# Stacking the split q and k rows of an attention kernel with wider transfers, ordered by dimension and part

## The chip, the cores and the metric

The kernel runs on one core of a Trainium2 chip. The metric is device time in microseconds of one execution. The profiled execution has a span of its own, from which all rows below come.

## The reference

One transformer block over x of shape (16, 256, 128) in float32: modulated layer norm, attention with 16 heads of dimension 8 and rotary embedding, gated residual, a second modulated layer norm, and a mixture of 8 experts of which each token takes 2.

```
q, k, v = proj(h); q, k = rope(q), rope(k)                 # (B, 16 heads, 256, 8)
scores = q @ k.T / sqrt(8), causal                         # softmax with the row maximum taken off
out = softmax(scores) @ v ; x = x + ga * (out @ Wo.T + b)
probs = softmax(h2 @ router.T); top 2, weights renormalised
x = x + gb * sum_k w_k * (gelu(h2 @ w_fc[e_k] + b_fc) @ w_proj[e_k] + b_proj)
```

## The kernel before

The program is written by hand for each engine: every engine has its own instruction stream and semaphores join them. It has two stages. The first goes over the 16 batch elements in 18 software-pipelined steps (`emit(s)`, s.t from -2 to 17); in step t the scores of batch t are computed, q, k and v of batch t+1 are prepared, and output projection, second norm and router of batch t-2 are done. The second stage (from about 841 us) is a loop over 78 tiles of 128 sorted rows, each with one expert.

Each step is cut into 12 units n = 0..11; a group g is four heads and has three units. In unit n the PE stream issues, in this order: `scores(u, d)`, the transposed scores for exp, of a unit seven behind (so n = 7 is the first unit of group 0, n = 10 of group 1, n = 1 of group 2 and n = 4 of group 3); `weigh`, the product with v (L1411, at n = 2, 5, 8, 11); the `fill` entries of `USES` (transposes and projections through two PSUM banks); and `scores_for_max(n)` (L1354, L1361), whose maxima DVE reduces (L1143).

The row maximum is subtracted within the score product. q and k are split into a high and a low float32r part, and q·k = qh·kh + qh·kl + ql·kh is one product over stacked rows. Each of the four heads of a group (w = 0..3) has 32 of the 128 partitions: 24 for 8 dimensions by 3 parts (`PARTS`), and two for the negative maximum in two parts, which meet rows of ones in k. `k_diag` (four blocks, one per head, zero elsewhere) and `q_stack` are two-fold buffered. [...]

- DVE makes `low` (L1090) at n = 6 of step t, after POOL has made `roped` and ACT `high`. `stack_rows` on SP waits for it and for the last score product of batch t-1, and then issues 24 transfers of 8 destination partitions (L495 for k, L498 for q, 32 KB each) and 2 that set the maxima rows of q to zero (L500). `scores_for_max(0)` of the next step waits for all 26 (`STACKED`).
- The maxima of group g are negated and split by DVE into `shifts`, turned by one PE transpose (`sh0` at n = 4, `sh1` at 7, `sh2` at 10, `sh3` at 1 of the next step; L1394), copied out by ACT (L796) and written to `q_stack` by `shift_rows(g)` on SP with 4 transfers of 4 partitions (L482). `scores` of that group's first unit waits for them.

SP issues everything in one order: the input x of three batches ahead, the x for the residual and the gate row, `shift_rows(3, -1)`, `shift_rows(0, 0)`, `stack_rows()`, `shift_rows(1, 0)`, `shift_rows(2, 0)`, and in steps 1 to 3 the weights and the fill of the sorted buffer (`sorted_dram` from `blank_s`, L523).

In step 12 DVE also builds the routing of the first 10 batches at n = 9, ahead of the values of v (L1100); in steps 13 to 17 POOL scatters rows to the sorted buffer (L609) between its causal selects (L650), up to six at n = 9.

Of the kernel before, what the change touches and what calls it, by code (L numbers as in the profile page):

```python
# [22 lines left out]
F32 = mybir.dt.float32  # L23
F32R = mybir.dt.float32r
# [9 lines left out]
P = 128  # L34
# [3 lines left out]
PARTS = 3 * DK  # L38
# [147 lines left out]
STACKED = 16 * (4 * 6 + 2)  # L186
SHIFTED = 16 * 4
# [18 lines left out]
def block_program(nc, x, c_t, wmod, wqkv, bqkv, wo, bo, router, w_fc, b_fc, w_proj, b_proj,  # L206
                  cos, sin, ident, causal, route, places, blank, out):
    with ExitStack() as ctx:
# [175 lines left out]
        qk_mm rot_mm v_mm qk_turned rot_turned roped_done high_done low_done stacked v_done  # L384
# [48 lines left out]
        def _(sp):  # L433
# [10 lines left out]
            def emit(s):  # L444
# [5 lines left out]
                if s.t == -2:  # L450

                    sp.wait_ge(S["zeroed"], 8)
                    for n in range(2):
                        for w in range(4):
                            sp.dma_start(k_diag[n][ROWS * w + PARTS:ROWS * w + PARTS + 2, :, w, :].bitcast(F32),
                                         rows[:].rearrange("p n r -> p (n r)")[0:2, 0:GROUPS * T].rearrange("p (g t) -> p g t", g=GROUPS)
                                         ).then_inc(S["ones_in"], 16)
# [17 lines left out]
                def shift_rows(g, d):  # L475

                    if s.has(d):
                        s.wait(sp, S["shift_out"], d, 4, g + 1)
                        for part in range(2):
                            for a in range(TILES):  # L480
                                at = (a * 2 + part) * 4
                                sp.dma_start(part_rows(q_stack[(s.t + d) % 2], part)[:, g, a * P:(a + 1) * P],  # L482
                                             shift_t[g % 2][at:at + 4, :].bitcast(F32)).then_inc(S["shift_in"], 16)

                def stack_rows():

                    if not s.has(1):
                        return
                    s.hold(sp, S["low_done"], 1, 1, 1, S["sp_passed"])
                    s.hold(sp, S["score_mm"], -1, UNITS, UNITS, S["sp_passed"])  # L490
                    n = (s.t + 1) % 2
                    for w in range(4):
                        for j, part in enumerate((high, low, high)):
                            at = ROWS * w + DK * j
                            sp.dma_start(k_diag[n][at:at + DK, :, w, :].bitcast(F32), part[ROWS * w:ROWS * (w + 1), 1, :].bitcast(F32)).then_inc(S["stacked"], 16)  # L495
                        for j, part in enumerate((high, high, low)):
                            at = ROWS * w + DK * j
                            sp.dma_start(q_stack[n][at:at + DK, :, :].bitcast(F32), part[ROWS * w:ROWS * (w + 1), 0, :].bitcast(F32)).then_inc(S["stacked"], 16)  # L498
                    for part in range(2):
                        sp.dma_start(part_rows(q_stack[n], part), zero_row[:].bitcast(F32).rearrange("p (o t) -> p o t", o=1).broadcast_to([4, GROUPS, T])  # L500
                                     ).then_inc(S["stacked"], 16)
# [353 lines left out]
        def _(dve):  # L855
# [218 lines left out]
            def emit(s):  # L1074
# [18 lines left out]
                def values():  # L1093
# [3 lines left out]
                    if s.t < 1:  # L1097
                        dve.wait_ge(S["zeroed"], 11)
# [459 lines left out]
```

## Time and profile before

| | |
|---|---|
| median of 3 runs | 1055.33 us (1054.72 to 1063.53) |
| profiled execution | 1062.45 us, span 1059.5 us |
| mean granted TensorE clock | 0.751 of full |
| PE busy | 573.3 us (54% of the span) |
| DVE busy | 420.6 us (40%) |
| POOL busy | 333.5 us (31%) |
| ACT busy | 306.9 us (29%) |

Busy times leave out the issue of transfers, which is SP's whole work here; SP shows only in the chain of work and in the timeline, as SPq. No engine is busy for more than 54% of the span, so what matters is who waits for whom in a step of the first stage, some 48 us long.

### The profile page before, as it was taken

Reading aid. Unit: us, or ns where it says so; the run is one execution under the profiler, and the core shown is the slowest. Engines: PE = TensorE matmul, PEld = TensorE weight load, DVE = VectorE, ACT = ScalarE, POOL = GpSimd, SP = SyncE. Lnnn points to the kernel's source line nnn. Section 1 sums busy time; section 2 is a strip of 40 time slices with the busy share of each in tenths; the row PEclk is TensorE's granted clock in tenths of the full one; section 3 lists DMA queues with packets and bytes.
Section 4 is the critical chain, followed back from the end, with each engine's and each line's share of the span. In section 5 each row is a group of like instructions: output and inputs, shape, how many; then the busy total and the mean of one; then the engine's idle time right before and its main releaser. Section 6 shows DMA issues by size and latency. Waiting matters only on the chain.

```text
span 1059.5 us, 14160 instructions
## 1 busy us (share of the span) xinstructions
PE 573.3 (54%) x3912; PEld 435.5 (41%) x3912; DVE 420.6 (40%) x1180; ACT 306.9 (29%) x859; POOL 333.5 (31%) x437
## 2 busy tenths in 40 slices
PE   2145273640337364544537373644538787789990
PEld 1133242430224242333424242433425587779990
DVE  3142151511225151524335252734324356445773
ACT  0012131310113121222213131212213366567770
POOL 5011131300112130302122131326346544775663
PEclk9666686865557676776768686766767699999995
DMA  2101042239710101010000011011111111332433
GB/s 70 42 27 32 32 114 76 85 75 132 71 39 21 43 14 38 18 34 26 26 31 21 32 28 44 18 41 47 32 52 37 52 38 49 75 72 79 119 111 100
DMA packets 70907, 55.42 MB, mean 52 GB/s; under 512 B 10842, under 2 KB 65187, under 8 KB 70736
## 3 DMA queue, kind: packets, MB, share of 16 engines
q1 hardware_dynamic: 66320, 46.45, 18.8%
q0 software_dynamic: 4544, 8.47, 2.4%
q8 instruction: 18, 0.29, 0.1%
q14 instruction: 25, 0.20, 0.1%
HBM read 25.40 MB, written 16.69 MB: 40 GB/s over the span
## 4 chain that ended last, share of the span: by engine, by line
SPq 32%; PE 28%; DVE 13%; issue 12%; DMA 7%; POOL 5%; ACT 1%; DVEq 1%; POOLq 0%; ACTq 0%
SPq L495 11%; SPq L498 11%; SPq L449 4%; PE ps_pv L1411 3%; PE ps_sc L1285 3%; DMA q_stacks<-shift_t 3%; PE misc L1456 3%; DVE maxima L1143 3%; SPq L482 3%; PE ps_max L1361 3%; PE ps_sc L1382 3%; POOL sorted_rows L609 3%; PE misc L1426 2%; DMA results<-after_k 2%; PE ps_pv L1292 2%
## 5 line engine op out<-in xcount | busy, mean ns | idle before, releaser
L1143 DVE TENSOR_REDUCE maxima<-ps_max 128x2 f32<-128x512 f32 (+1 forms) x192 | 132.6, 691 | 496.4 <-PE ps_max L1363 430.8
L781 ACT ACTIVATE probs<-ps_sc 128x512 f32<-128x512 f32 x192 | 114.6, 597 | 534.6 <-PE ps_sc L1382 418.9
L1382 PE MATMUL ps_sc<-q_stacks,k_diags 128*128 128x256 f32 x256 | 87.6, 435 | 285.1 <-DMA q_stacks<-shift_t 285.1
L650 POOL TENSOR_SCALAR_AFFINE_SELECT probs<-probs 128x512 f32<-128x512 f32 x128 | 84.4, 664 | 392.4 <-ACT probs L781 392.2
L1382 PEld LDWEIGHTS ps_sc<-q_stacks,k_diags 128*128 128x128 f32 x256 | 60.2, 271 | 293.5 <-DMA q_stacks<-shift_t 251.8
L618 POOL DMA_INDIRECT results<-after_k x78 | 79.6, 1021 | 65.2 <-DVE after_k L942 52.4
L747 ACT ACTIVATE after_k<-ps_sc,after_k 128x128 f32<-128x128 f32 x312 | 98.5, 373 | 1.5 <-PE ps_sc L1285 1.2
L1285 PE MATMUL ps_sc<-x_in,after_k 128*128 128x128 f32 x624 | 87.7, 285 | 5.3 <-DVE after_k L934 4.8
L1361 PE MATMUL ps_max<-k_diags,q_stacks 128*128 128x512 f32 x128 | 84.2, 659 | 0.0
L1285 PEld LDWEIGHTS ps_sc<-x_in,after_k 128*128 128x128 f32 x624 | 78.0, 197 | 8.8 <-issue 7.3
L1411 PE MATMUL ps_pv<-probs,v_wides 128*32 128x256 f32 (+1 forms) x1024 | 75.7, 430 | 1.8 <-POOL probs L650 1.7
L609 POOL DMA_INDIRECT sorted_rows<-rows,slots x64 | 63.6, 994 | 18.0 <-issue 14.4
L933 DVE COPY after_k<-wfc_s 128x644 f32 x78 | 43.6, 559 | 31.0 <-issue 30.9
L1386 PE MATMUL ps_sc<-q_stacks,k_diags 128*128 128x128 f32 x256 | 50.1, 327 | 0.0
L658 POOL TENSOR_TENSOR roped<-turned_a,turned_b 128x512 f32<-128x512 f32 x16 | 20.3, 1271 | 84.4 <-DVE turned_b L1083 84.4
L1411 PEld LDWEIGHTS ps_pv<-probs,v_wides 128*32 128x32 f32 x1024 | 32.5, 135 | 34.1 <-issue 22.0
L1363 PE MATMUL ps_max<-mask_b,ident_b 128*128 128x256 bf16 x128 | 45.6, 356 | 0.0
L1354 PE MATMUL ps_max<-k_diags,q_stacks 128*128 128x512 f32 x64 | 35.9, 560 | 17.0 <-DMA q_stacks<-zero_row 17.0
L1386 PEld LDWEIGHTS ps_sc<-q_stacks,k_diags 128*128 128x128 f32 x256 | 43.9, 242 | 0.6 <-issue 0.6
L1292 PE MATMUL ps_max<-after_k 128*128 128x128 f32 x312 | 42.6, 281 | 0.6 <-DVE after_k L942 0.6
L1292 PE MATMUL ps_pv<-after_k 128*128 128x128 f32 x312 | 41.9, 277 | 0.9 <-ACT after_k L747 0.9
L1456 PE MATMUL misc<-h_t,wqk_s 128*128 128x256 f32 x128 | 39.8, 441 | 0.7 <-ACT h_t L813 0.7
(145 smaller groups left out, 935.2 us busy)
## 6 DMA issues: line engine op xcount, KB each, us to landing
sorted_rows<-blank_s SPq DMA_DIRECT2D x1, 5070.0 KB, 50.7
after_k<-sorted_rows SPq DMA_DIRECT2D x78, 65.0 KB, 2.0
k_diags<-high SPq DMA_DIRECT2D x128, 32.0 KB
q_stacks<-high SPq DMA_DIRECT2D x128, 32.0 KB
q_stacks<-shift_t SPq DMA_DIRECT2D x256, 2.0 KB
gate_now<-gate_rows SPq DMA_DIRECT2D x16, 256.0 KB, 3.6
x_in<-in_x SPq DMA_DIRECT2D x16, 128.0 KB, 2.2
k_diags<-low SPq DMA_DIRECT2D x64, 32.0 KB
```

The source lines that it names most:

```text
L495: sp.dma_start(k_diag[n][at:at + DK, :, w, :].bitcast(F32), part[ROWS * w:ROWS * (w + 1), 1, :].bitcast(F32)).then_inc(S["stacked"], 16)
L498: sp.dma_start(q_stack[n][at:at + DK, :, :].bitcast(F32), part[ROWS * w:ROWS * (w + 1), 0, :].bitcast(F32)).then_inc(S["stacked"], 16)
L609: nc.gpsimd.indirect_dma_start(sorted_dram, bass.IndirectOffsetOnAxis(ap=slots[:, k, n:n + 1], axis=0), rows[:, n, :], None).then_inc(S[si ...
L747: nc.scalar.activation(act[u % 2][:, hc, :], ps_sc[u % 2][:, hc * P:(hc + 1) * P], ACT.Gelu_apprx_tanh, bias=staged[u % 3][:, HID + hc:HID ...
L781: nc.scalar.activation(probs[:, g % 2, c], ps_sc[u % 2][:], ACT.Exp, scale=SCALE).then_inc(S["exp_done"], 1)
L1143: nc.vector.tensor_reduce(to, of, AX, ALU.max).then_inc(S["max_done"], 1)
L1285: last = nc.tensor.matmul(ps_sc[u % 2][:, hc * P:(hc + 1) * P], staged[u % 3][:, hc * P:(hc + 1) * P], row_t[u % 2], start=True, stop=True)
L1292: last = nc.tensor.matmul(ps_y[u % 2][:, 0:D], act[u % 2][:, hc, :], staged_proj[u % 3][:, hc, :], start=(hc == 0), stop=(hc == HC - 1))
L1361: nc.tensor.matmul(bank[:], q[:, g, P:T], ks[:, g, w:w + 2, :].rearrange("p w k -> p (w k)"), start=True, stop=False, skip_group_check=True)
L1382: last = nc.tensor.matmul(bank[:, n * T:(n + 1) * T], ks[:, g, 2 * c + n, 0:P], q[:, g, :], start=True, stop=True)
L1386: last = nc.tensor.matmul(bank[:, w * P:(w + 1) * P], ks[:, g, w, P:T], q[:, g, P:T], start=True, stop=True)
L1411: last = nc.tensor.matmul(ps_pv[ROWS * w:ROWS * (w + 1), a * P:T], vw[:, a, 4 * g + w, :], both[:, w, :] if a == 0 else later[:, w, :], st ...
```

## The change

Within the 32 partitions of a head the order of rows becomes dimension-major: partition 4·d + part, with `WAYS` = 4 parts per dimension, of which three hold q or k and the fourth is empty, but for partitions 3 and 19 of each head, which hold the two rows for the maximum. With that, one transfer can fill one part for all heads and dimensions at once: the destination is every fourth partition, the source all 128 partitions of `high` or `low`.

- q: 3 transfers of 128 KB straight into `q_stack`, and 1 instead of 2 for the zeros (8 partitions).
- k: 3 transfers of 128 KB into a new `k_stack` (`stack_k`), then, after their completion, 4 of 128 KB from it to the blocks of `k_diag` (`spread_k`). The ones rows are written once into `k_stack` (1 transfer for 8) and go along with every spread.
- maxima: the PE transposes each half of the group's shifts by itself (2 transposes for 1) so that `shift_t` is 8 partitions by 256, ACT copies 8x256 for 128x128, and `shift_rows` is 1 transfer for 4.
- `scores_for_max(0)` waits for `stacked` and for `k_spread`; ACT's `high` for `stacked` and `k_stacked`. POOL sets `k_stack` to zero at the start. Per batch SP issues 18 transfers for 45.

```diff
-STACKED = 16 * (4 * 6 + 2)
-SHIFTED = 16 * 4
+STACKED = 16 * 4
+SPREAD = 16 * 4
+SHIFTED = 16
...
-                        for part in range(2):
-                            for a in range(TILES):
-                                at = (a * 2 + part) * 4
-                                sp.dma_start(part_rows(q_stack[(s.t + d) % 2], part)[:, g, a * P:(a + 1) * P],
-                                             shift_t[g % 2][at:at + 4, :].bitcast(F32)).then_inc(S["shift_in"], 16)
-
-                def stack_rows():
...
+                        sp.dma_start(shift_rows_of(q_stack[(s.t + d) % 2])[:, g, :], shift_t[g % 2][:].bitcast(F32)).then_inc(S["shift_in"], 16)
+
+                def stack_k():
+
+                    if s.has(1):
+                        s.hold(sp, S["low_done"], 1, 1, 1, S["sp_passed"])
+                        s.hold(sp, S["k_spread"], 0, SPREAD, SPREAD, S["sp_passed"])
+                        for n, part in enumerate((high, low, high)):
+                            sp.dma_start(way(k_stack, n), part[:, 1, :].bitcast(F32)).then_inc(S["k_stacked"], 16)
+
+                def stack_q():
+
+                    if s.has(1):
+                        s.hold(sp, S["score_mm"], -1, UNITS, UNITS, S["sp_passed"])
+                        q = q_stack[(s.t + 1) % 2]
+                        for n, part in enumerate((high, high, low)):
+                            sp.dma_start(way(q, n), part[:, 0, :].bitcast(F32)).then_inc(S["stacked"], 16)
+                        sp.dma_start(shift_rows_of(q), zero_row[:].bitcast(F32).rearrange("p (o t) -> p o t", o=1).broadcast_to([8, GROUPS, T])
                                      ).then_inc(S["stacked"], 16)
+
+                def spread_k():
+
+                    if s.has(1):
+                        s.hold(sp, S["k_stacked"], 1, 48, 48, S["sp_passed"])
+                        if s.t == -1:
+                            sp.wait_ge(S["ones_in"], 16)
+                        for w in range(4):
+                            at = slice(ROWS * w, ROWS * (w + 1))
+                            sp.dma_start(k_diag[(s.t + 1) % 2][at, :, w, :].bitcast(F32), k_stack[at].bitcast(F32)).then_inc(S["k_spread"], 16)
 
                 shift_rows(3, -1)
                 shift_rows(0, 0)
-                stack_rows()
+                stack_k()
+                stack_q()
                 shift_rows(1, 0)
+                spread_k()
                 shift_rows(2, 0)
...
-                    nc.scalar.activation(shift_t[g % 2][:], misc[BANK[f"sh{g}"]][:, 0:P], ACT.Copy).then_inc(S["shift_out"], 1)
+                    nc.scalar.activation(shift_t[g % 2][:], misc[BANK[f"sh{g}"]][0:8, 0:T], ACT.Copy).then_inc(S["shift_out"], 1)
...
                     if m == 0:
                         s.wait(pe, S["stacked"], 0, STACKED, STACKED)
+                        s.wait(pe, S["k_spread"], 0, SPREAD, SPREAD)
...
-                    nc.tensor.transpose(bank[:, 0:P], shifts[:, g % 2, :].bitcast(F32), ident_s[:]).then_inc(S["shift_tr"], 1)
+                    for a in range(TILES):
+                        last = nc.tensor.transpose(bank[:, a * P:(a + 1) * P], shifts[:, g % 2, a, :].bitcast(F32), ident_s[:])
+                    last.then_inc(S["shift_tr"], 1)
```

## Rows read from the trace of the kernel before

**Rows 1.** The page's chain that ended last, shares of the span by line
```profile
SPq L495 11%; SPq L498 11%; SPq L449 4%; PE ps_pv L1411 3%; PE ps_sc L1285 3%; DMA q_stacks<-shift_t 3%; PE misc L1456 3%; DVE maxima L1143 3%; SPq L482 3%; PE ps_max L1361 3%; PE ps_sc L1382 3%; POOL sorted_rows L609 3%; PE misc L1426 2%; DMA results<-after_k 2%; PE ps_pv L1292 2%
```

**Rows 2.** Waits, whole span: us in total, times, longest
```profile
PE ps_sc L1382 <- DMA q_stacks<-shift_t: 285.1, 20, 39.5
```

**Rows 3.** The chain, 436 to 461 us: start, duration, what
```profile
438.07 0.69 DVE low L1090
...
439.02 0.72 SPq L495
...
456.23 0.58 SPq L500
...
457.54 0.56 SPq L482
...
459.25 1.53 DMA q_stacks<-shift_t
```

**Rows 4.** Timeline of PE: start, us, what [idle before <-releaser]
```profile
66.64 0.80 PE L1382 MATMUL ps_sc<-q_stacks,k_diags 128*128 128x256 f32 x2 [2.42 <-DMA q_stacks<-shift_t]
...
147.59 0.79 PE L1382 MATMUL ps_sc<-q_stacks,k_diags 128*128 128x256 f32 x2 [2.52 <-DMA q_stacks<-shift_t]
...
280.73 0.79 PE L1382 MATMUL ps_sc<-q_stacks,k_diags 128*128 128x256 f32 x2 [39.47 <-DMA q_stacks<-shift_t]
...
460.82 0.80 PE L1382 MATMUL ps_sc<-q_stacks,k_diags 128*128 128x256 f32 x2 [15.48 <-DMA q_stacks<-shift_t]
...
700.27 0.80 PE L1382 MATMUL ps_sc<-q_stacks,k_diags 128*128 128x256 f32 x2 [14.44 <-DMA q_stacks<-shift_t]
...
747.53 0.80 PE L1382 MATMUL ps_sc<-q_stacks,k_diags 128*128 128x256 f32 x2 [15.04 <-DMA q_stacks<-shift_t]
...
794.44 0.80 PE L1382 MATMUL ps_sc<-q_stacks,k_diags 128*128 128x256 f32 x2 [16.91 <-DMA q_stacks<-shift_t]
...
812.79 0.51 PE L1382 MATMUL ps_sc<-q_stacks,k_diags 128*128 128x256 f32 x2 [1.08 <-DMA q_stacks<-shift_t]
...
834.53 0.74 PE L1382 MATMUL ps_sc<-q_stacks,k_diags 128*128 128x256 f32 x4 [0.70 <-DMA q_stacks<-shift_t]
```

**Rows 5.** Timeline of all engines after that stall: transposes, first weigh, next step's first maximum
```profile
461.62 2.03 PE L1426 MATMUL misc<-ident_s,heads_t 128*128 128x128 f32 x8
...
464.52 0.86 PE L1411 MATMUL ps_pv<-probs,v_wides 128*32 128x256 f32 x16
...
469.12 0.49 PE L1354 MATMUL ps_max<-k_diags,q_stacks 128*128 128x512 f32 x1
```

**Rows 6.** A store of 256 KB out of 128 partitions, from SP's timeline
```profile
989.56 0.38 SPq L552 DMA_DIRECT2D out<-x  x1
```

**Rows 7.** The page's transfers: count, KB each, us from issue to landing
```profile
x_in<-in_x SPq DMA_DIRECT2D x16, 128.0 KB, 2.2
```

**Rows 8.** Windows: PE, PEld, DVE, ACT, POOL busy (x), PEclk, DMA share, GB/s
```profile
439.00:457.00 18.00, 5.71 (x38) 3.73 (x38) 4.05 (x13) 2.04 (x4) 3.87 (x7) 0.63 0.13 44
...
460.80:493.30 32.50, 24.48 (x158) 16.68 (x158) 17.08 (x42) 10.97 (x24) 8.80 (x13) 0.79 0.07 24
...
797.40:819.50 22.10, 17.75 (x131) 11.80 (x130) 12.76 (x32) 8.69 (x20) 14.76 (x20) 0.81 0.13 41
...
841.00:1059.00 218.00, 169.40 (x1371) 160.06 (x1363) 123.73 (x340) 131.02 (x475) 121.37 (x128) 0.92 0.29 80
```

**Rows 9.** Start of the first stage: first stack transfer on SP, first product on PE
```profile
34.13 0.70 SPq L495 DMA_DIRECT2D k_diags<-high  x1
...
54.30 0.77 PE L1354 MATMUL ps_max<-k_diags,q_stacks 128*128 128x512 f32 x1 [17.04 <-DMA q_stacks<-zero_row]
```

**Rows 10.** Timeline of DVE (step 12) and POOL (steps 13 and 14) beside the stalls
```profile
691.35 0.40 DVE L1100 TENSOR_TENSOR v_wides<-misc,bqkv_s 128x256 f32<-128x256 f32 x1
...
738.33 0.62 POOL L650 TENSOR_SCALAR_AFFINE_SELECT probs<-probs 128x512 f32<-128x512 f32 x1
...
785.22 0.64 POOL L650 TENSOR_SCALAR_AFFINE_SELECT probs<-probs 128x512 f32<-128x512 f32 x1
```

More of the change, by code:

```diff
@@ L37 @@
 ROWS = 32
-PARTS = 3 * DK
+WAYS = ROWS // DK
 UNITS = 3 * GROUPS
@@ L289, in block_program @@
         k_diag = [k_diags[:, n] for n in range(2)]
-        zero_row = sb("zero_row", [4, T], F32R)
+        k_stack = sb("k_stack", [P, GROUPS, T], F32R)
+        zero_row = sb("zero_row", [8, T], F32R)
         maxima = sb("maxima", [P, TILES, HEADS])
-        shifts = sb("shifts", [P, 2, P], F32R)
-        shift_t = [sb(f"shift_t{n}", [P, P], F32R) for n in range(2)]
+        shifts = sb("shifts", [P, 2, TILES, P], F32R)
+        shift_t = [sb(f"shift_t{n}", [8, T], F32R) for n in range(2)]
         probs = sb("probs", [P, 2, UNITS // GROUPS, 512])
@@ L383, in block_program @@
         causal_done stats_done moments_done eps_done rstd_done z_done zt_done ht_done
-        qk_mm rot_mm v_mm qk_turned rot_turned roped_done high_done low_done stacked v_done
+        qk_mm rot_mm v_mm qk_turned rot_turned roped_done high_done low_done k_stacked stacked k_spread v_done
         max_mm max_done shift_high shifts_done shift_tr shift_out shift_in score_mm exp_done pv_mm heads_done
@@ L423, in expert_at, with way, shift_rows_of @@
             return v[:, bass.ds(i + u // RING, 1), u % RING]
-        def part_rows(t, part):
-            return t[PARTS + part::ROWS].bitcast(F32)
+        def way(t, n):
+            return t[n::WAYS].bitcast(F32)
+        def shift_rows_of(t):
+            return t[WAYS - 1::ROWS // 2].bitcast(F32)
         def round_of(n):
@@ L450, in emit @@
                 if s.t == -2:
[L452 to L457, printed above, removed]
+                    sp.wait_ge(S["zeroed"], 9)
+                    sp.dma_start(shift_rows_of(k_stack), rows[:].rearrange("p n r -> p (n r)")[0:8, 0:GROUPS * T].rearrange(
+                        "p (g t) -> p g t", g=GROUPS)).then_inc(S["ones_in"], 16)
                 if s.t == -1:
@@ L478, in shift_rows @@
                         s.wait(sp, S["shift_out"], d, 4, g + 1)
-                        for part in range(2):
-                            for a in range(TILES):
-                                at = (a * 2 + part) * 4
-                                sp.dma_start(part_rows(q_stack[(s.t + d) % 2], part)[:, g, a * P:(a + 1) * P],
-                                             shift_t[g % 2][at:at + 4, :].bitcast(F32)).then_inc(S["shift_in"], 16)
-                def stack_rows():
[L487 to L500, printed above, removed]
-                                     ).then_inc(S["stacked"], 16)
@@ L585, in _ @@
         def _(pool):
-            for t, v in ((k_diags[:, 0].bitcast(F32), 0.0), (q_stacks[:].bitcast(F32), 0.0), (v_wides[:], 0.0),
+            for t, v in ((k_stack[:].bitcast(F32), 0.0), (k_diags[:, 0].bitcast(F32), 0.0), (q_stacks[:].bitcast(F32), 0.0), (v_wides[:], 0.0),
                          (zero_row[:].bitcast(F32), 0.0), (shifts[:].bitcast(F32), 0.0),
-                         (rows[:].rearrange("p n r -> p (n r)")[0:2, 0:GROUPS * T], 1.0), (half_s[:], -0.5),
+                         (rows[:].rearrange("p n r -> p (n r)")[0:8, 0:GROUPS * T], 1.0), (half_s[:], -0.5),
                          (k_diags[:, 1].bitcast(F32), 0.0)):
@@ L770, in high_part @@
                     s.wait(act_e, S["stacked"], 0, STACKED, STACKED)
+                    s.wait(act_e, S["k_stacked"], 0, 48, 48)
                     nc.scalar.activation(high[:].rearrange("p c t -> p (c t)"), roped[:], ACT.Copy).then_inc(S["high_done"], 1)
@@ L1097, in values @@
                     if s.t < 1:
-                        dve.wait_ge(S["zeroed"], 11)
+                        dve.wait_ge(S["zeroed"], 12)
                     bias = bqkv_s[:, 2 * D:3 * D].rearrange("p (o h d) -> p o h d", o=1, h=HEADS).broadcast_to([P, TILES, HEADS, DK])
```

15 lines of the change are left out of this document (7 added, 8 removed).

## The prediction

> **What bounds the kernel now.** I read the page's chain first, because no engine is busy for much more than half of the span. It puts 22% of the span on two lines that do nothing but issue transfers on SP, L495 and L498 [rows 1]; 22% of 1059.5 us is 233 us. The table of waits says who pays: PE waits 285.1 us for the transfers of the maxima, in 20 waits [rows 2], and ACT, DVE and POOL wait behind PE. These transfers are small. The chain of one step shows why they are late. `low` is done at 438.76; from 439.02 SP issues 24 transfers at 0.71 us each, two zero transfers, then the four of `shift_rows(1)` from 457.54; the last lands at 460.78 [rows 3], and PE, which has stood for 15.48 us since 445.34, goes on at 460.82 [rows 4]. So at n = 10 PE waits for one small transfer that stands in SP's queue behind 26 others, none of which PE needs before n = 0 of the next step. The bound is SP's issue time, not moved bytes: the DMA engines are 13% busy meanwhile at 44 GB/s [rows 8].
>
> Of the 20 waits five are something else: 2.42, 2.52, 39.47, 1.08 and 0.70 [rows 4]. The 39.47 (n = 4 of step 4) is the fill of the sorted buffer, which no edit shortens. What is left, 285.1 - 46.2 = 238.9 us, is the n = 10 wait of steps 0 to 14, 15.9 each. The stretch between two of them is 32.5 us [rows 8]; 32.5 + 15.4 is the period of 47.9.
>
> **The change, part by part.**
>
> *Stack transfers ahead of `shift_rows(1)`.* SP issues 3 for k, 3 for q and 1 for zeros instead of 26, then 1 shift transfer instead of 4. No row has a copy of 128 source partitions into every fourth partition. The nearest rows: 32-partition copies inside SBUF, period 0.71 (24 fill 17.2 us) [rows 3], and a 128-partition store, 0.38 [rows 6]. If instead the cost grew with source rows, the way from the 4-row shift transfer (0.56) to the 32-row copy (0.71) [rows 3] is 5 ns a row, which would be 1.2 us at 128; the store of 128 partitions speaks against it. I take 0.55, between the two nearest, and keep 0.38 to 1.2. Then from 439.02: 6 x 0.55 + 0.58 + 0.56 = 4.4 us of issue, and 1.53 + 0.04 to land and release: 445.0. PE arrives at 445.34, so the wait is gone, with nothing to spare. At 0.71 it is 0.6 us; at 1.2, 3.6. I put 0.5 us a step, 7.5 in 15. Bytes: 768 KB for q and k in about 3.3 us. 44 GB/s at a share of 0.13 means 338 GB/s at full share [rows 8], so 2.3 us of DMA time: not late.
>
> By the Trainium skill ("DMA: Bandwidth & Descriptors", why a DMA increments its semaphore by 16) a transfer runs on the largest number up to 16 that divides the slowest dimension of both sides, and for fewer than 16 the issuing queue writes the missing increments itself. The old copies have 8 destination rows, the new 32; the row with 128 partitions is the cheaper one, 0.38 against 0.71 [rows 3, 6], which agrees. By that rule the new issues cost 0.4 and the 7.5 us of residue would be 0.
>
> *`spread_k`.* It stands behind `shift_rows(1)` and waits for `k_stacked`. Third k transfer issued at 440.7, landed 2.2 later by the nearest row of 128 KB [rows 7], 442.9: before SP gets there at 443.5. Four issues end at 445.7 (at 1.2: 452.2), landing by 448 (454.4). Needed by `scores_for_max(0)`, which comes 8.3 us after the n = 10 product [rows 4, 5]: 445.4 + 8.3 = 453.7, or 457.3 in the slow-issue case, where PE is late too. The cover is 5.8 us (2.9), so it costs nothing; if PE ran those 8.3 us faster, at most 2 of it would go. Queued behind SP's wait is `shift_rows(2)`, whose data ACT has only 1.6 us after n = 10 and which PE wants at n = 1, some 9 us later; then the inputs of later steps. Nothing there is urgent.
>
> *Start.* PE waits 17.04 us for the first stack, which SP begins at 34.13 [rows 9]. Here the chain of two transfers is open: 7 issues to 38.0 (k landed by 38.0), 4 more to 40.2, 2 to land: 42.2 instead of 54.3. Gain 12.1 (10 to 13.5). The added zeroing of `k_stack` on POOL and the 7 fewer ones transfers lie before `low` of batch 0 exists and cost nothing; without that cover it would be about 1 us.
>
> *Shift transfers.* Three issues fewer are 1.65 us earlier landing. That shortens the four short waits by 1.65 + 1.65 + 1.08 + 0.70 = 5.1 and, in step 3 to 4, starts the long fill 1.65 sooner and ends the wait behind it 1.65 sooner: 8.4 together. Elsewhere these waits were not open.
>
> *Transposes.* 64 more on PE. Eight of this shape take 1.82 to 2.03 us right after a stall [rows 5], 0.23 each, about half at full clock; 0.17 x 4 = 0.7 a step, of which I count two thirds as the rest falls into waits of PE for DVE. 16 steps: +7 (0 to 13). ACT's copy has twice the elements per lane, and ACT is busy 11 of 32.5 us: nothing.
>
> *What the stall hid.* `weigh` of group 0 comes 3.7 us after n = 10 [rows 4, 5] and needs v and two causal selects. In an ordinary step they are there. In step 12 PE would be at n = 10 at 700.27 - 14.44 = 685.8 and at `weigh` at 689.5, but DVE, held by routing, has v at 691.75: +2.2. In steps 13 and 14 POOL's six scatters hold the select until 738.95 and 785.86 [rows 10], where `weigh` would come at 747.53 - 15.04 + 3.7 = 736.2 and 781.2: +2.8 and +4.6. Sum +9.6.
>
> *Clock.* The stretch between two stalls has a granted clock of 0.79, of which the two levels, 1.2 and 2.4 GHz, are a mix; 22 us at the start of step 15, which has no such stall inside, show 0.81 [rows 8]. PE's waits of about 2 us for DVE stay, and so does most of the mix. From 0.79 to 0.81, 24.5 us of PE work shrink by 0.6, a third of it swallowed by those waits: 0.4 a step, 6 in all, from 0 up to rival B.
>
> *Sum.* 1059.5 - 238.9 + 7.5 - 12.1 - 8.4 + 7 + 9.6 - 6 = 818. The median of the runs shown lies 4.2 below this span (1055.33 against 1059.5), so the forecast for the median is **814 us**, a step of about 32.8 for 47.9.
>
> **Rivals.**
>
> *A: SP's chain still ends last.* The many-row copies cost more to issue or land late behind 128 KB each. 3.6 us at n = 10 at 1.2 a copy instead of 0.5 is 15 x 3.1 = 47: about 860. For it: no row shows this shape, and in my sum the chain arrives just 0.3 us before PE. Against it: 0.38 for a larger store, 87% idle DMA engines. Half of that effect gives 837.
>
> *B: PE warms up.* With the long stalls gone PE is busy for 75% of a step, near the 78% of the second stage, where the clock is 0.92 [rows 8]. From 0.79 to 0.92 the 24.5 us of work [rows 8] shrink by 3.5, a third of it swallowed by waits for DVE: 2.3 a step, 15 x 2.3 - 6 = 29: about 785. Against it stand the 22 us at 0.81, with PE 80% busy.
>
> The Trainium skill ("TensorE: Matmul & The Clock Gate", HAM clock gate) has the clock at 1.2 GHz for an idle and 2.4 GHz for a busy array, which speaks for this rival.
>
> *C: the serial k chain makes it slower.* If the new copies moved only at the 44 GB/s that the stack now shows [rows 8], the 1.28 MB of stack and spread would need 29 us, plus two landings, 33 after `low`, where today the next step's first product comes 30.4 after it (438.8 to 469.1) and every step would be some 3 us longer: 1055 + 45 = 1100. It decides below about 50 GB/s. Against it: the same row's share of 0.13, and 128 KB in 2.2 us [rows 7].
>
> *D: no change* would need the n = 10 wait to be set by something else than SP's issue; rows 3 leave no room for it.
>
> **Chances.** Forecast with its own range 798 to 830: 0.56. A: 0.22 (830 to 880). B: 0.17 (760 to 798). C: 0.03; other mishaps with a time above 880, D included: 0.02. The range of 8 in 10 takes B down to 783 and A up to 848, leaving out about 0.2. A measurement here can tell 1% from no change. All cases but C and D are faster by over 1%: 0.96; within 1%: 0.01; slower: 0.03.
>
> **What would show each step.** Stack issues: SP's timeline, duration of the six 128-row copies (0.55; 0.38 or 1.2 tell the bounds apart). n = 10: PE's waits for q_stacks<-shift_t, 285 before, should be about 50, of which the fill of the sorted buffer is some 37. `spread_k`: no wait of L1354 for `k_diags` transfers beyond the first, which ends near 42. Period of an ordinary step: 32 to 33. Steps 12 to 14: PE waits for v or the selects of 2 to 5 us. Clock: windows of a whole step at 0.78 to 0.83. SP's lines should leave the chain, and PE and DVE take their place. I am wrong if PE still waits over 2 us a step for a transfer, if a step is above 34.5 or below 31 us, or if a new wait shows at n = 0.

## The result, and the profile of the changed kernel

The changed kernel takes **849.32 us** (median of 10, 844.19 to 856.22) where the kernel before takes 1058.05 on the same chip (10 runs, 1054.29 to 1065.09): a ratio of 0.8025 with an interval of 0.7992 to 0.8057. The direction and most of the size came as forecast; the time lies 35 us above the predicted 814 and 1.3 us above the upper end of the range.

| | before | after |
|---|---|---|
| span of the profiled execution | 1059.5 us | 846.1 us |
| mean granted clock | 0.751 | 0.821 |
| PE busy | 573.3 us (54%) | 573.9 us (68%) |
| bytes on the hardware queue q1 | 46.45 MB | 54.80 MB |

First the page's chain of the changed kernel, which answers to [rows 1], by engine and by line:

```profile
PE 42%; DVE 20%; issue 12%; SPq 10%; DMA 7%; POOL 7%; ACT 1%; DVEq 1%; POOLq 0%; ACTq 0%
PE ps_pv L1425 6%; PE misc L1470 5%; SPq L455 4%; PE ps_max L1373 4%; PE ps_sc L1297 4%; DVE maxima L1155 4%; POOL sorted_rows L620 3%; PE ps_sc L1394 3%; PE misc L1407 2%; PE ps_pv L1304 2%; DMA q_stacks<-shift_t 2%; PE misc L1440 2%; PE ps_max L1304 2%; PE ps_max L1375 2%; DVE z L938 2%
```

The two stack lines, 22% of the span before, are gone from it, and SP's issues as a whole are 10% of the chain for 32%; PE and DVE lead. Next the table of waits of the changed kernel (us in total, times, longest), beside [rows 2]:

```profile
PE ps_sc L1394 <- DMA q_stacks<-shift_t: 62.8, 16, 39.2
...
PE ps_pv L1425 <- POOL probs L661: 9.6, 4, 3.8
...
PE misc L1407 <- DVE logits L1213: 8.1, 8, 4.7
...
PE ps_max L1366 <- DMA k_diags<-k_stack: 6.5, 1, 6.5
```

The wait for the maxima fell from 285.1 to 62.8 us. Of that 39.20 is the fill of the sorted buffer, 1.08 one short wait, and 22.5 is what remains at n = 10 in 14 of 15 steps. Two waits are longer: for POOL's causal selects (1.7 us before) and for the copy of `logits` (0.5 before). Now the changed kernel's timeline of SP in step 7, and of PE and DVE after it, which answers to [rows 3, 4]:

```profile
322.09 0.68 DVE L1102 TENSOR_TENSOR low<-roped,high 128x512 fp32r<-128x512 f32 x1
...
323.00 0.60 SPq L490 DMA_DIRECT2D k_stack<-high  x1
323.65 0.60 SPq L490 DMA_DIRECT2D k_stack<-low  x1
...
325.07 1.18 SPq L498 DMA_DIRECT2D q_stacks<-high  x2
...
326.93 0.68 SPq L499 DMA_DIRECT2D q_stacks<-zero_row  x1
327.74 0.65 SPq L482 DMA_DIRECT2D q_stacks<-shift_t  x1
328.58 2.65 SPq L510 DMA_DIRECT2D k_diags<-k_stack  x4
...
329.59 0.50 PE L1394 MATMUL ps_sc<-q_stacks,k_diags 128*128 128x256 f32 x2 [0.23 <-DMA q_stacks<-shift_t]
...
330.12 0.17 DVE L1213 COPY logits<-misc 128x16 f32 x1
...
330.43 0.41 PE L1407 MATMUL misc<-ident_s,shifts 128*128 128x128 f32 x2 [0.34 <-DVE logits L1213]
```

A copy of 128 source partitions is issued in 0.60 us, and the shift transfer lands just as PE gets there: from the end of `low` (322.77) to the product (329.59) it is 6.82 us, where it was 22.06 before. In the ordinary step 0.23 us of the stall is left. In the others there is more. From PE's timeline of the changed kernel, the longest of the waits that the stall left behind or had hidden:

```profile
44.55 0.77 PE L1366 MATMUL ps_max<-k_diags,q_stacks 128*128 128x512 f32 x1 [6.49 <-DMA k_diags<-k_stack]
...
62.95 0.80 PE L1394 MATMUL ps_sc<-q_stacks,k_diags 128*128 128x256 f32 x2 [4.47 <-DMA q_stacks<-shift_t]
...
90.48 0.80 PE L1394 MATMUL ps_sc<-q_stacks,k_diags 128*128 128x256 f32 x2 [4.41 <-DMA q_stacks<-shift_t]
...
124.99 0.51 PE L1394 MATMUL ps_sc<-q_stacks,k_diags 128*128 128x256 f32 x2 [2.80 <-DMA q_stacks<-shift_t]
...
158.15 0.51 PE L1394 MATMUL ps_sc<-q_stacks,k_diags 128*128 128x256 f32 x2 [1.74 <-DMA q_stacks<-shift_t]
...
228.72 0.77 PE L1394 MATMUL ps_sc<-q_stacks,k_diags 128*128 128x256 f32 x2 [1.50 <-DMA q_stacks<-shift_t]
...
507.64 0.66 PE L1407 MATMUL misc<-ident_s,shifts 128*128 128x128 f32 x2 [4.67 <-DVE logits L1213]
...
546.32 1.51 PE L1425 MATMUL ps_pv<-probs,v_wides 128*32 128x256 f32 x16 [2.90 <-POOL probs L661]
...
577.39 0.79 PE L1394 MATMUL ps_sc<-q_stacks,k_diags 128*128 128x256 f32 x2 [2.15 <-DMA q_stacks<-shift_t]
...
583.69 1.49 PE L1425 MATMUL ps_pv<-probs,v_wides 128*32 128x256 f32 x16 [2.69 <-POOL probs L661]
...
612.67 1.51 PE L1425 MATMUL ps_pv<-probs,v_wides 128*32 128x256 f32 x16 [3.80 <-POOL probs L661]
```

Windows cut both kernels at the same instructions: the n = 10 product of step 4, that of step 11, and the first expert tile. After (PE, PEld, DVE, ACT, POOL busy; clock; DMA share; GB/s), with one ordinary step as the second row:

```profile
228.72:466.79 238.07, 176.95 (x1135) 120.13 (x1135) 126.91 (x319) 79.71 (x168) 71.05 (x111) 0.79 0.20 56
329.59:363.66 34.07, 25.46 (x163) 17.06 (x163) 18.37 (x47) 11.36 (x24) 10.42 (x17) 0.80 0.20 56
466.79:634.74 167.95, 116.49 (x783) 79.91 (x784) 85.21 (x281) 53.71 (x116) 85.09 (x117) 0.78 0.22 60
```

The same two stretches before:

```profile
310.34:652.04 341.70, 176.67 (x1107) 119.80 (x1107) 127.66 (x322) 76.94 (x168) 72.01 (x112) 0.70 0.09 28
652.04:846.45 194.41, 114.41 (x765) 78.58 (x766) 83.01 (x276) 51.66 (x116) 83.67 (x114) 0.72 0.13 41
```

| stretch | before | after | change | forecast | missing |
|---|---|---|---|---|---|
| start to n = 10 of step 4 | 310.34 | 228.72 | -81.6 | -99.7 | 18.1 |
| steps 5 to 11 | 341.70 | 238.07 | -103.6 | -105.0 | 1.4 |
| step 12 to the first expert tile | 194.41 | 167.95 | -26.5 | -36.6 | 10.1 |
| experts | 213.05 | 211.36 | -1.7 | 0 | -1.7 |

The forecast column is the prediction's own terms, dealt out to the stretches. The middle came out within 1.4 us. The 28 us that are missing lie at both ends, in the steps that differ from the ordinary one.

### The profile page after: what moved, and what is told of

Its sections match the earlier page's. It is cut to its first block, busy times and chain, and to the rows that moved or that the text cites. A ratio compares the mean times of both kernels' runs of the same rounds, so it can differ in the third digit from the quotient of the medians.

```text
span 846.1 us, 13896 instructions
## 1 busy us (share of the span) xinstructions
PE 573.9 (68%) x3976; PEld 434.8 (51%) x3976; DVE 422.6 (50%) x1180; ACT 313.6 (37%) x859; POOL 334.0 (39%) x438
## 3 DMA queue, kind: packets, MB, share of 16 engines
q1 hardware_dynamic: 72912, 54.80, 28.1%
## 4 chain that ended last, share of the span: by engine, by line
PE 42%; DVE 20%; issue 12%; SPq 10%; DMA 7%; POOL 7%; ACT 1%; DVEq 1%; POOLq 0%; ACTq 0%
PE ps_pv L1425 6%; PE misc L1470 5%; SPq L455 4%; PE ps_max L1373 4%; PE ps_sc L1297 4%; DVE maxima L1155 4%; POOL sorted_rows L620 3%; PE ps_sc L1394 3%; PE misc L1407 2%; PE ps_pv L1304 2%; DMA q_stacks<-shift_t 2%; PE misc L1440 2%; PE ps_max L1304 2%; PE ps_max L1375 2%; DVE z L938 2%
## 5 line engine op out<-in xcount | busy, mean ns | idle before, releaser
L1394 PE MATMUL ps_sc<-q_stacks,k_diags 128*128 128x256 f32 x256 | 83.6, 416 | 62.8 <-DMA q_stacks<-shift_t 62.8
L1394 PEld LDWEIGHTS ps_sc<-q_stacks,k_diags 128*128 128x128 f32 x256 | 57.0, 254 | 70.0 <-issue 39.5
L1373 PE MATMUL ps_max<-k_diags,q_stacks 128*128 128x512 f32 x128 | 82.7, 647 | 0.0
L620 POOL DMA_INDIRECT sorted_rows<-rows,slots x64 | 64.0, 1000 | 18.1 <-issue 14.2
L1407 PE MATMUL misc<-ident_s,shifts 128*128 128x128 f32 x128 | 33.5, 354 | 34.3 <-DVE turned_b L1095 22.7
L1470 PE MATMUL misc<-h_t,wqk_s 128*128 128x256 f32 x128 | 44.6, 484 | 0.7 <-ACT h_t L825 0.7
L1398 PEld LDWEIGHTS ps_sc<-q_stacks,k_diags 128*128 128x128 f32 x256 | 44.1, 242 | 0.6 <-issue 0.6
## 6 DMA issues: line engine op xcount, KB each, us to landing
sorted_rows<-blank_s SPq DMA_DIRECT2D x1, 5070.0 KB, 50.9
```

Source lines behind the costliest of these rows:

```text
L620: nc.gpsimd.indirect_dma_start(sorted_dram, bass.IndirectOffsetOnAxis(ap=slots[:, k, n:n + 1], axis=0), rows[:, n, :], None).then_inc(S[si ...
L1373: nc.tensor.matmul(bank[:], q[:, g, P:T], ks[:, g, w:w + 2, :].rearrange("p w k -> p (w k)"), start=True, stop=False, skip_group_check=True)
L1394: last = nc.tensor.matmul(bank[:, n * T:(n + 1) * T], ks[:, g, 2 * c + n, 0:P], q[:, g, :], start=True, stop=True)
L1398: last = nc.tensor.matmul(bank[:, w * P:(w + 1) * P], ks[:, g, w, P:T], q[:, g, P:T], start=True, stop=True)
L1470: last = nc.tensor.matmul(bank[:, n * T:(n + 1) * T], wqk_s[:, at + n, :], h_t[:], start=True, stop=True)
```

## The experiments

Each ratio is against the kernel before on the same chip, medians 1052.08 to 1052.50 us there. One wait has to be read with care. The fill of the sorted buffer, 5 MB, took 50.7 us from issue to landing in the profile of the kernel before and 50.9 in that of the changed kernel, but 43.8 to 45.5 in all eleven experiments, e1 (the kernel before with another order) and e11 (the changed kernel itself) among them. The row of the changed kernel and that of e11:

```profile
sorted_rows<-blank_s SPq DMA_DIRECT2D x1, 5070.0 KB, 50.9
...
sorted_rows<-blank_s SPq DMA_DIRECT2D x1, 5070.0 KB, 44.8
```

So some 6 us less of waiting behind the fill, in any of them, is no effect of its edit; both kernels' medians are lower there too (1052 for 1058, 840 for 849).

### Order alone, width alone

**e1** takes the kernel before, with its 26 stack transfers, and moves one of the maxima's transfers ahead of them:

```diff
 shift_rows(0, 0)
-stack_rows()
 shift_rows(1, 0)
+stack_rows()
 shift_rows(2, 0)
```

> The kernel before with one line moved: shift_rows(1) is issued ahead of the 26 stack transfers; nothing else changes, all 45 transfers a batch stay. Theory (PE's 15.9 us at n = 10 is the queue order on SP, and the stack itself is needed only at n = 0 of the next step): the n = 10 wait of L1382 falls from 15.4 us to about 0, and a new wait of 6 to 8 us shows on L1354 at n = 0, since the stack (26 issues, 18.4 us, from about 441) lands near 461 and PE is at n = 0 at 453.7. Step about 40 us for 47.9, time 925 to 950 us. Rival (bytes or the DMA engines, or SP's issue time as a whole, set the step, so that order does not matter): step stays at 46 to 48 us, time above 1030 us.

Measured: 978.62 us, ratio 0.9302 (0.9272 to 0.9332). Its table of waits:

```profile
PE ps_max L1354 <- DMA q_stacks<-zero_row: 132.7, 15, 17.0
PE ps_sc L1382 <- DMA q_stacks<-shift_t: 50.6, 22, 34.2
```

The waits at n = 10 are gone, which shows their cause: SP's order. In their place PE waits at n = 0 for the last of the 26, 3.6 to 15.8 us in 14 later steps (the 17.0 is the start, as before). So 19 us of issue are too many for one step in either place. The order alone gives 7% of the time, less than the 925 to 950 us expected. In the seven middle steps the new wait is 7.6 us on average, as expected, but in the steps before them it is 15.84, 12.28, 10.10 and 8.54; and PE now waits 16.6 us for `logits` and 13.4 for POOL, for 0.5 and 1.7 before.

**e2** makes the same move in the changed kernel:

```diff
 shift_rows(0, 0)
+shift_rows(1, 0)
 stack_k()
 stack_q()
-shift_rows(1, 0)
 spread_k()
```

> The changed kernel with shift_rows(1) issued ahead of stack_k and stack_q. Theory (of the 28 us by which the forecast was short, the waits for the shift transfer left at n = 10, 22.5 us in 15 steps and 1.5 to 4.5 us each in the first four and last three steps, come from the seven stack issues ahead of it): these waits go to under 5 us in all, k_spread still lands before n = 0, time 20 us below the changed kernel, 825 to 832 us, ratio to before 0.78 to 0.787. Rival (the time that PE gains at n = 10 is lost again at the next wait for DVE or for a PSUM bank): the waits go but the time stays within 6 us of 849.

Measured: 832.46 us, ratio 0.7913 (0.7889 to 0.7937). Its waits:

```profile
PE ps_sc L1394 <- DMA q_stacks<-shift_t: 37.0, 5, 31.6
...
PE misc L1407 <- DVE logits L1213: 17.7, 14, 5.5
...
PE ps_max L1366 <- DMA k_diags<-k_stack: 11.9, 3, 6.3
```

The time is above the 825 to 832 us expected, and the ratio above 0.78 to 0.787. With the shift ahead of the stack the n = 10 waits are gone but for the first steps. Of the fall from 62.8 us of waits for the maxima to 37.0, 7.6 is the shorter fill. The fair neighbour is e11, the changed kernel again: 52.6 us of these waits and a ratio of 0.7986, so the order is worth 0.7% here. The middle stretch is no faster (238.6 us in the changed kernel, in e11 and here, from one transpose of the maxima to another): there waits of 0.25 for a transfer and 0.3 to 0.6 for `logits` were traded for 1.08 for `logits`. The late steps are no faster either, 379.5 us from n = 10 of step 11 to the end for 378.1 in e11: what is gained at n = 10 is waited for POOL, 15.2 us for 9.7. The gain is in the first steps, up to n = 10 of step 4. Here e2 and then e11, columns as above:

```profile
0.00:212.54 212.54, 109.62 (x714) 74.38 (x715) 92.97 (x250) 51.00 (x106) 57.40 (x84) 0.81 0.50 110
0.00:223.46 223.46, 119.33 (x715) 81.58 (x715) 90.11 (x250) 50.45 (x105) 57.05 (x84) 0.77 0.50 105
```

Of the 10.9 us, 1.3 is the fill. Waits of 13.5 us at n = 10 have become 0.5, while 5.6 for the spread have come at n = 0 and 3.9 at another product of step 2; and PE's work is 9.7 us shorter at a higher granted clock. How much of the gain is the waits and how much the clock, these two profiles don't separate.

Against e1 this is the width alone, with the same order in both: 0.9302 to 0.7913, 14 points, where the order is worth 7 with narrow transfers and about 1 with wide ones.

**e4** goes the other way and puts all of `spread_k` ahead of the shift:

```diff
 stack_q()
-shift_rows(1, 0)
 spread_k()
+shift_rows(1, 0)
```

> The changed kernel with spread_k ahead of shift_rows(1). Theory (whatever SP issues between low and shift_rows(1) is paid in full at n = 10): the wait for k_stacked is short there (the third k transfer lands about when SP arrives), so the shift transfer comes 4 x 0.66 = 2.6 us plus up to 1 us later; the wait at n = 10 is 0.25 + 2.9 us in ordinary steps, 15 x 3 = 45 us slower than the changed kernel: 890 to 900 us. Rival (SP stands for a whole landing of 2 us or more before the spread): 4.5 us or more a step, above 915 us.

Measured: 882.67 us, ratio 0.8396 (0.8366 to 0.8426). PE waits for the shift at n = 10 of every step; from its timeline:

```profile
342.97 0.80 PE L1394 MATMUL ps_sc<-q_stacks,k_diags 128*128 128x256 f32 x2 [3.10 <-DMA q_stacks<-shift_t]
...
381.50 0.51 PE L1394 MATMUL ps_sc<-q_stacks,k_diags 128*128 128x256 f32 x2 [3.35 <-DMA q_stacks<-shift_t]
```

So `spread_k` behind `shift_rows(1)` is worth 4 points. At n = 10 the chain has no slack: what is put in front of the shift on SP, PE pays for. The mechanism is as expected, the price a little under it.

### Parts of the width

**e3** is e2 with the old path of the maxima: one transpose, ACT's copy of 128x128, and four transfers a group.

```diff
-sp.dma_start(shift_rows_of(q_stack[(s.t + d) % 2])[:, g, :], shift_t[g % 2][:].bitcast(F32)).then_inc(S["shift_in"], 16)
+for part in range(2):
+    for a in range(TILES):
+        at = (a * 2 + part) * 4
+        rows_of = q_stack[(s.t + d) % 2][WAYS - 1 + part * ROWS // 2::ROWS].bitcast(F32)
+        sp.dma_start(rows_of[:, g, a * P:(a + 1) * P], shift_t[g % 2][at:at + 4, :].bitcast(F32)).then_inc(S["shift_in"], 16)
```

> As the run before it (shift_rows(1) first), with the old path of the maxima: one transpose, a 128x128 copy and four transfers of 4 partitions a group, 30 transfers a batch. The layout of the rows and the stacks stay new. Theory (the 64 added transposes cost PE about 1 us of busy time a step, 25.4 for 24.4, most of it on the path): 8 to 14 us faster than the run before it, if the four transfers of about 0.5 us each are hidden when they are not behind the stacks. Rival (the transposes fall into waits of PE, and the later landing of the maxima opens the waits at n = 4, 7 and 10): within 3 us or slower than it.

Measured: 840.43 us, ratio 0.7981 (0.7960 to 0.8003), 7 parts in a thousand above e2. So the gain of 8 to 14 us didn't come: the middle stretch is 241.44 us against 238.64, at a granted clock of 0.76 for 0.80. Taken together, the wider maxima cost nothing and may be a small gain. What the second transpose costs by itself isn't shown, as e3 changes the landing of the maxima too and its six runs have a clock of 0.804 to 0.816, where four of e2's five have 0.831 to 0.834.

**e8** is e2 without the detour of k: `high` and `low` go straight into `k_diag` in 12 transfers of 8 partitions, 23 a batch for 18.

```diff
-    for n, part in enumerate((high, low, high)):
-        sp.dma_start(way(k_stack, n), part[:, 1, :].bitcast(F32)).then_inc(S["k_stacked"], 16)
+    for w in range(4):
+        for n, part in enumerate((high, low, high)):
+            sp.dma_start(k_diag[(s.t + 1) % 2][ROWS * w + n:ROWS * (w + 1):WAYS, :, w, :].bitcast(F32),
+                         part[ROWS * w:ROWS * (w + 1), 1, :].bitcast(F32)).then_inc(S["k_spread"], 16)
```

> shift_rows(1) first, q by 3 transfers, but k straight into its blocks by 12 transfers of 8 rows, without k_stack and spread; 22 transfers a batch and 8 at the start for the ones. Theory (once shift_rows(1) is ahead, the stack has until n = 0, some 14 us after low, and any chain shorter than that is free): 12 x 0.71 + 3 x 0.60 + 0.7 + 0.65 + 1.5 to land is 13.2 us after low, just inside; ordinary steps stay at 34 us, the first step starts 2 to 3 us later, the short steps 0 to 2 lose up to 3 us each: 832 to 842. Rival (the two-stage k, with its wait between, is what makes the change work): above 850.

Measured: 850.08 us, ratio 0.8090 (0.8059 to 0.8120), some 8 us above the range that I gave it and at the edge of the rival's. PE waits 23.5 us in four early steps (10.03, 7.55, 4.43, 1.53) for the last stack transfer, where e2 waits 11.9 in three for the spread, and not at all in the ordinary ones, so the detour pays where steps are short. The waits are 12 of the 18 us between the two. Some of the rest may be clock: in the profile, which is of its slowest run (858.83), three steps ran slow (below).

**e7** asks what an issue costs. It copies k by the same three transfers into the same 128 partitions, and q into 32 adjacent partitions a part in place of every fourth; the zero transfer is left out and exp's scale cut, so its output isn't the reference's.

```diff
-sp.dma_start(way(k_stack, n), part[:, 1, :].bitcast(F32)).then_inc(S["k_stacked"], 16)
+sp.dma_start(k_stack[:, n, :].bitcast(F32), part[:, 1, :].bitcast(F32)).then_inc(S["k_stacked"], 16)
...
-sp.dma_start(way(q, n), part[:, 0, :].bitcast(F32)).then_inc(S["stacked"], 16)
+sp.dma_start(q[ROWS * n:ROWS * (n + 1)].bitcast(F32), part[:, 0, :].bitcast(F32)).then_inc(S["stacked"], 16)
```

> What a stack transfer costs SP. shift_rows(1) first, but the three k transfers write 128 partitions in the shape of their source (128x256) and the three q transfers write 32 adjacent partitions instead of every fourth; the zero transfer is left out and the exponential has its scale divided by 1000, so the output is not the reference's. If the 0.60 us a transfer comes from the different shapes of the two sides, k takes about 0.4 us and q 0.60; if it comes from the step of four partitions, q takes about 0.4; if it belongs to any copy inside SBUF, both stay at 0.60. Step as with shift_rows(1) first, 34 us.

SP's timeline, first k and then q:

```profile
308.76 0.53 SPq L492 DMA_DIRECT2D k_stack<-high  x1
309.34 0.59 SPq L492 DMA_DIRECT2D k_stack<-low  x1
...
310.75 1.25 SPq L500 DMA_DIRECT2D q_stacks<-high  x2
312.05 0.60 SPq L500 DMA_DIRECT2D q_stacks<-low  x1
```

Between 0.53 and 0.63 for all here, and medians of 0.56 to 0.60 over the run: neither the step between the destination partitions nor the change of shape makes the 0.60. It took 833.02 us in one run, like e2.

### The late steps

Here e2 is the base. **e5** moves POOL's third batch of scatters from n = 9 to n = 10, behind the causal select that PE waits for:

```diff
-if n in (0, 5, 9):
-    sort_some((0, 5, 9).index(n))
+if n in (0, 5, 10):
+    sort_some((0, 5, 10).index(n))
```

> shift_rows(1) first, as before, and in steps 13 to 17 POOL's third portion of scatters goes from n = 9 (ahead of the causal select of n = 10) to n = 10 (behind that select). Theory (10 us of the missing 28 are in the steps of the sort, where PE's product with v waits for a select behind up to six scatters, 15.2 us in all in the profile of shift_rows(1) first, since the stall at n = 10 no longer hides them): these waits fall to under 6 us, time 6 to 10 us less than 832: 822 to 827. Rival (POOL has no slack left in these steps, so the scatters only delay the selects of n = 0 and 1): the waits move to the next product with v, within 3 us of 832.

**e6** is e5, and moves the copy of `logits` and the values of v on DVE ahead of the maxima of unit 9; **e9** is e2 with that move alone:

```diff
+    if n == LOGITS_AT and s.has(-2):
...
+    if n == 9 and s.has(1):
+        values()
...
-    if n == LOGITS_AT and s.has(-2):
...
-    if n == 9 and s.has(1):
-        values()
```

> As the run before it, and DVE at n = 9 copies the logits and adds v ahead of the maxima of unit 9 instead of behind them, so that the two PSUM banks that PE takes at n = 10 come free earlier. Theory (a wait of PE for the copied logits, 1.08 us a step, has taken the place of the wait for the shift transfer in the ordinary steps, which is why they stay at 34.1 us): the wait is gone, each of some 12 steps 0.7 to 1.1 us shorter, time 8 to 12 us less than the run before it. Rival (DVE is late by the same work a little later and PE waits for the maxima or z instead): within 3 us of it.

> shift_rows(1) first and DVE's copy of the logits and v ahead of the maxima of unit 9, with the scatters where the changed kernel has them. Theory (the two effects of the last pair are separate: the late scatters cost about 4 us, the earlier bank gave 9): 832 - 9 = 823 us, 819 to 827, ratio to before 0.778 to 0.785; no wait for logits in ordinary steps, selects behind scatters cost PE 14 to 17 us. Rival (the 9 us came from PE's clock, which held 0.68 for three steps of the one profile and not of the other): 829 to 834.

Measured: e5 837.05 us, 0.7959 (0.7934 to 0.7984); e6 828.12, 0.7861 (0.7827 to 0.7895); e9 828.53, 0.7865 (0.7831 to 0.7899). Moving the scatters is no gain: PE's waits for POOL go from 15.2 us (e2) to 16.3, since the scatters, one unit later, hold the next select; e6 and e9, which differ by this move alone, have the same ratio. Freeing the two banks early takes away the 1.08 a step for `logits` and is worth 9 us between e5 and e6, but only some 5 between e2 and e9 (0.7913 and 0.7865), whose intervals overlap; I can't give it one price. In the profiles the seven middle steps take 236.6 us in e9 for 238.6 in e2, so the 7.5 us of waits for `logits` that are taken away there give back 2.0, at a granted clock of 0.77 for 0.80.

**e10** is e9 with the same 40 scatters dealt out evenly:

```diff
-SORT_PARTS = (0, 4, 6, 12, 16, 18, 24, 28, 30, 36, 38, 40, 40, 40, 40, 40)
+SORT_PARTS = (0, 4, 7, 10, 14, 17, 20, 24, 27, 30, 34, 37, 40, 40, 40, 40)
```

> As the run before it, and POOL's 40 scatters of steps 13 to 16 in portions of 3 or 4 at n = 0, 5 and 9 instead of 4, 2 and 6. Theory (PE waits at its first product with v for a select that stands behind six scatters of 1.26 us each; with three of them ahead it is 3.8 us earlier): the waits of 15 us for POOL fall to 5 or less, time 6 to 10 us less than the run before it. Rival (POOL is full in these steps: 12 scatters, 15 us, and 10 us of its own work in a step of 34 to 38; the delay only moves, as it did with the late scatters): within 3 us.

Measured: **812.76 us, ratio 0.7710 (0.7677 to 0.7744)**, more than the 6 to 10 us below e9 that were expected. The profile is of its slowest run, 821.36 us. What PE waits for POOL in e10:

```profile
532.76 0.86 PE L1425 MATMUL ps_pv<-probs,v_wides 128*32 128x256 f32 x16 [0.41 <-POOL probs L661]
...
563.93 0.86 PE L1425 MATMUL ps_pv<-probs,v_wides 128*32 128x256 f32 x16 [1.83 <-POOL probs L661]
...
587.58 1.51 PE L1425 MATMUL ps_pv<-probs,v_wides 128*32 128x256 f32 x16 [2.09 <-POOL probs L661]
```

These waits fall from 18.8 us in e9 to 5.1, and the median by 16 us. In the two profiles the stretch from n = 10 of step 11 to the end takes 367.8 us for 375.8; the rest of the 16 is not placed. So it was the burst of six, not its place, that the stall had hidden. This is the best version, faster than both kernels.

**e11** is the changed kernel again, beside e9 and e10:

> The changed kernel itself, on the same chip as its variants, so that they are compared without the difference of chips: 0.8025 of the kernel before, 843 to 848 us where before takes 1052. Its distance to shift_rows(1) first is then 11 to 14 us.

Measured: 840.47 us, 0.7986 (0.7953 to 0.8019), below the 843 to 848 expected, with 52.6 us of waits for the maxima in its profile, 32.9 of them behind the fill. On one chip, then, the order of SP, the two banks and the even scatters take 27.7 us off the changed kernel (840.47 to 812.76).

## Why the prediction was right, and where it was wrong

**What bounds.** Right. SP's issue ahead of `shift_rows(1)` set the n = 10 wait: e1 removes it by order alone, e4 brings part of it back by four transfers, and rival D is out.

**n = 10, the first step that failed.** The prediction took the average stall, 15.9, and let "0.5 us a step, 7.5 in 15" remain. Measured are 22.5: 4.47, 4.41, 2.80, 1.74, 1.50 in steps 0 to 4, about 0.25 in most of steps 5 to 11, 1.80 in step 10, and 0.56, 1.86 and 2.15 in steps 12 to 14. The edit shortens the chain from `low` to the product by 22.06 - 6.82 = 15.24 us in step 7, and by 13.9 to 15.5 in steps 0 to 4. A stall longer than that leaves a rest, and an average hides it. The stalls before, in steps 0 to 4:

```profile
88.34 0.80 PE L1382 MATMUL ps_sc<-q_stacks,k_diags 128*128 128x256 f32 x2 [16.41 <-DMA q_stacks<-shift_t]
...
129.55 0.79 PE L1382 MATMUL ps_sc<-q_stacks,k_diags 128*128 128x256 f32 x2 [19.18 <-DMA q_stacks<-shift_t]
...
176.70 0.80 PE L1382 MATMUL ps_sc<-q_stacks,k_diags 128*128 128x256 f32 x2 [16.74 <-DMA q_stacks<-shift_t]
...
224.74 0.80 PE L1382 MATMUL ps_sc<-q_stacks,k_diags 128*128 128x256 f32 x2 [17.14 <-DMA q_stacks<-shift_t]
...
310.34 0.80 PE L1382 MATMUL ps_sc<-q_stacks,k_diags 128*128 128x256 f32 x2 [14.21 <-DMA q_stacks<-shift_t]
```

Less each step's own shortening (15.5, 14.7, 13.9, 15.4 and 13.9) they leave 0.9, 4.5, 2.8, 1.8 and 0.3, together some 10 of the 14.9 us measured there. The rest is PE coming sooner, in steps 0 and 4: in step 0 it stood at n = 10 at 71.93, 6.29 us after `low` began (65.64), and stands there now at 58.48, 2.69 after (55.79). So the term was mis-sized by 15 us, more than half of what is missing. SP's chain ends last, as in rival A, by over 1 us in 8 of 15 steps and not in all, and the time lies in A's range; but A's reason isn't the one, as a copy costs 0.60 us and not 1.2. e2, which takes the stack out of this chain, is faster than the changed kernel, as this asks.

**Issue time.** 0.55 was taken, 0.60 measured, and 0.65 to 0.68 for transfers of 8 partitions where I had 0.56 and 0.58. From 323.00 to the end of the shift's issue at 328.39 it is 5.4 us for the 4.4 forecast, 1 us a step, of which 0.4 comes back as the last transfer lands 1.20 us after its issue for 1.57; the "nothing to spare" of the prediction became the 0.23 to 0.27 us of the ordinary steps. By the Trainium skill ("DMA: Bandwidth & Descriptors", why a DMA increments its semaphore by 16) a copy with 32 destination rows leaves the issuing queue no increments to write. The estimate of 0.4 for it came from that and from the store of [rows 6]. e7 and this timeline show 0.60 for copies inside SBUF whatever the rows on the other side, so that way to no residue didn't hold.

**What the stall hid, the second step that failed.** The step gave 9.6 us in steps 12 to 14. Measured: 4.67, 2.90 and 2.69, and 3.80 in step 15, which was not foreseen (0.48 there before), 14.1 together. The kinds of wait were right, but for step 12: PE there is held, one unit sooner, by the bank that DVE's `logits` frees, and not by v. I had followed v and the selects and not who else holds the banks. That copy stands behind the routing on DVE in step 12 (502.55 to 507.34), so e9, which issues it earlier in the unit but still behind the routing, frees the ordinary steps of their 1.08 and still waits 4.01 in this one. e10 takes away most of the wait for POOL.

**Start.** 12.1 us were forecast and 9.75 measured (54.30 to 44.55), with a wait of 6.49 for the spread; PE's first product waits 17.3 us for 16.2, SP's ones transfer comes at 13.80 for 12.69, and the first stack transfer at 34.92 for 34.13. The added zeroing on POOL, 0.95 us, is what lies ahead of them; in e8, which has no `k_stack`, that first wait is 16.5 and the first stack transfer comes at 34.34. The prediction named this price, "about 1 us", and took the cover for given. The eleven issues from there take 7.45 us for the 6.05 forecast, which is most of the rest.

**Spread, short waits, transposes.** `spread_k` costs nothing in any step after the first, as forecast. Three of the four short waits are gone and one is 1.08, 5.6 us less for the 5.1 forecast. Transposes: PE's busy time in the middle is 176.95 us with 28 instructions more, 176.67 before, and e3 gets no time back for them. The 7 us don't show, and neither do the 6 us that the clock was to give back; these runs don't tell whether both came and cancelled or neither.

**Middle steps and clock.** 103.6 us less for 105.0, at a granted clock of 0.79 in the middle and 0.80 in one step, inside the 0.78 to 0.83 given. Rival B is out: PE is busy for 74% of these steps and the clock, 0.79 of full, stays a mix of 1.2 and 2.4 GHz. By the Trainium skill ("TensorE: Matmul & The Clock Gate", HAM clock gate) the busier array would have had the higher clock; it rose from 0.70 to 0.79 over the stretch, as idle time fell away, but not to the 0.92 of the second stage. The step of 32.8 came from a fast stretch [rows 8]; the middle's average before was 341.70 / 7 = 48.8, which less 15 is 33.8, and 34.0 is measured: the difference held, though both the step before and the step after were about 1 us longer than the prediction had them.

**The sum.** Of the 28 us missing, 15 are the rest at n = 10, 4.5 the waits that the stall hid, 2.35 the start. Some 6 us are spread over the early and late steps. The largest piece that can be placed lies between n = 10 of step 1 and PE's arrival at n = 10 of step 2: 31.71 us for 27.89 without the waits for transfers, in which PE's work took 25.78 us for 23.16, at a granted clock of 0.76 for 0.83. The others stay open. Rival C is out: `spread_k` waits for nobody and DMA shows a share of 0.20.

## What to carry to other kernels

When an edit shortens a chain, subtract the shortening from each stall by itself and never from their average, and ask in each step when the waiting engine will arrive; the steps with the longest stalls and the least work in between, at both ends of a pipeline, decide whether the gain is whole. Before a stall is taken away, list everything that ends under it, buffers and banks that other engines free included, and not only the operands of the next instruction. In a queue served in order, the transfer that is wanted first goes first, and a burst of work on a helper engine is dealt out evenly rather than moved.

## What the runs showed of the hardware that was not expected

**One step, two clocks.** Steps with the same instructions run in two ways. Two windows of one step each from e5 (columns as above):

```profile
216.81:253.85 37.04, 28.43 (x163) 19.54 (x163) 18.04 (x47) 11.48 (x24) 10.34 (x16) 0.68 0.20 56
361.00:394.95 33.95, 24.91 (x163) 16.88 (x163) 18.43 (x47) 11.59 (x24) 10.35 (x17) 0.80 0.20 57
```

DVE, ACT and POOL do the same work in the same time; PE's work takes 28.43 or 24.91 us, and the step 3.1 us more at the lower clock. From one `high` on ACT to the next, e5 has three steps of 37.3 to 37.6 us in a row and then 33.8 to 34.2, e8 the same (36.3, 37.2, 37.6), and e2 none: some 10 us of a span. The profiles of e5 and e8 are those of their slowest runs, 9 us above their medians. That is as large as the difference between several variants here, so part of what e3, e5 and e8 lost against e2 may be this and not their edits. What starts it was not found.

**Issue on SP.** 0.35 to 0.47 us for a transfer between HBM and 128 partitions (0.38 for the store), 0.60 for a copy of 128 partitions inside SBUF, 0.67 to 0.70 where 8 partitions are written, 0.65 for the 8-partition shift of 8 KB and 0.50 for one of 4 (0.56 for the first of four). Neither the bytes nor the step between partitions explains the order of these; only the number of transfers counts much.

**One fill, two lengths.** The same 5 MB fill of the sorted buffer took 50.7 and 50.9 us in the first two profiles and 43.8 to 45.5 in the eleven others. PE's wait behind it was 39.2 us in one profile of the changed kernel and 32.9 in the other. The cause was not looked for.
